# Placing the softmax denominator of an attention job at feed-forward group 12 of a chunk, where it was at group 10

**Profile.** One profiled execution on the slowest core, in us unless ns is written; L12 is line 12 of the kernel. 1 busy time (PEld: TensorE's weight loads), 2 busy tenths in 40 slices (PEclk: granted clock), 3 DMA queues, 4 the chain that ended last, 5 costly groups with the idle time before them and its releaser, 6 DMA issues.

```text
span 4368.3 us, 59970 instructions; the slowest of 8 cores (4352.0 to 4368.3 us)
## 1 busy us (share of the span) xinstructions
PE 4269.8 (98%) x20754; PEld 1828.1 (42%) x20754; DVE 1658.2 (38%) x2200; ACT 1609.3 (37%) x2164; POOL 447.5 (10%) x851
## 2 busy tenths in 40 slices
PE   7999999999999999999999999999999999999998
PEld 3444444444444444444444434344444444444443
DVE  4243543332434423323443343532435323323334
ACT  2324444333244433333322244443333433333332
POOL 1111011011010011011011101011010110011010
PEclk9999999999999999999999999999999999999999
DMA  9544434445554344344485534344355443444343
GB/s 168 94 82 66 68 57 74 65 64 85 126 97 89 58 77 69 63 70 71 93 156 97 85 59 71 55 69 74 66 87 126 65 77 67 63 71 75 64 70 97
DMA packets 146477, 352.70 MB, mean 81 GB/s; under 512 B 17416, under 2 KB 17544, under 8 KB 144656
## 3 DMA queue, kind: packets, MB, share of 16 engines
q0 software_dynamic: 121856, 297.92, 42.9%
q1 hardware_dynamic: 23472, 50.87, 3.8%
q10 hardware_dynamic: 864, 0.09, 0.0%
HBM read 629.90 MB, written 16.78 MB: 148 GB/s over the span
## 4 chain that ended last, share of the span: by engine, by line
PE 89%; issue 5%; DVE 4%; DMA 2%; DVEq 0%; SPq 0%; ACT 0%; ACTq 0%; POOLq 0%
PE pA L462 40%; PE pB L569 35%; PE pA L501 3%; PE pV L533 3%; PE pS L517 2%; DVE acc L868 2%; PE pS L432 1%; DMA ows<-ow 1%; PE pA L517 1%; PE pV L432 1%; DVE y L922 1%; PE pB L551 1%; DVE hl L875 1%; PE pS L402 1%; PE pV L408 1%
## 5 line engine op out<-in xcount | busy, mean ns | idle before, releaser
L569 PE MATMUL pB<-W,h 128*128 128x512 bf16 x8192 | 1854.0, 379 | 3.5 <-DVE y L918 2.2
L462 PE MATMUL pA<-xn,W 128*128 128x512 bf16 x8192 | 1799.5, 380 | 2.3 <-ACT xn L629 1.5
L922 DVE TENSOR_TENSOR y<-pB,y 128x512 f32<-128x512 f32 x960 | 658.0, 688 | 2251.1 <-PE pB L569 2250.6
L669 ACT ACTIVATE h<-pA,b1s 128x512 bf16<-128x512 f32 x1024 | 703.6, 687 | 1461.8 <-PE pA L462 1461.8
L569 PEld LDWEIGHTS pB<-W,h 128*128 128x128 bf16 x8192 | 770.0, 98 | 1035.0 <-issue 166.4
L462 PEld LDWEIGHTS pA<-xn,W 128*128 128x128 bf16 x8192 | 782.7, 98 | 943.1 <-issue 16.8
L868 DVE TENSOR_TENSOR acc<-acc,X 128x1024 f32<-128x1024 f32 x384 | 468.7, 1221 | 20.6 <-DVE acc L868 0.9
L706 ACT ACTIVATE X<-pS 128x1024 bf16<-128x1024 f32 x256 | 261.7, 1022 | 556.9 <-PE pS L519 542.1
L287 POOL DMA_DIRECT2D W<-w x512 | 270.2, 529 | 1586.3 <-PE pA L462 1553.6
L293 POOL DMA_DIRECT2D W<-w x256 | 135.4, 535 | 2132.4 <-PE pB L569 2132.4
L706 ACT ACTIVATE X<-pA 128x1024 bf16<-128x1024 f32 x256 | 260.4, 1017 | 0.0
(11 more groups left out here) (113 smaller groups left out, 1570.1 us busy)
## 6 DMA issues: line engine op xcount, KB each, us to landing
W<-w POOLq DMA_DIRECT2D x512, 256.0 KB, 4.4
W<-w POOLq DMA_DIRECT2D x256, 512.0 KB, 7.1
xt<-x SPq DMA_DIRECT2D x64, 256.0 KB, 4.2
out<-og SPq DMA_DIRECT2D x64, 256.0 KB, 2.8
xt<-x SPq DMA_DIRECT2D x24, 512.0 KB, 4.9
qws<-qw POOLq DMA_DIRECT2D x32, 256.0 KB, 4.3
ows<-ow POOLq DMA_DIRECT2D x7, 1024.0 KB, 10.7
y<-x SPq DMA_DIRECT2D x8, 512.0 KB, 16.0
```

Source lines behind the costliest of these rows:

```text
L462: mm = e.matmul(A[i % 2], W1[:, u, cc, :], xn[half][:, cc, ts * 512:(ts + 1) * 512], start=(cc == 0), stop=(cc == 7))
L569: mm = e.matmul(B[r % 2], h[:, u, t * 128:(t + 1) * 128], W2[:, dh, u, :], start=(u == 0), stop=(u == 7))
L669: e.activation(out=h[:, u, ts * 512:(ts + 1) * 512], in_=A[i % 2], func=AF.Gelu, bias=b1[:, uh * 8 + u, e_i:e_i + 1]).then_inc(s_h, 1)
L922: e.tensor_tensor(out=y[:, dh, t, :], in0=B[RG[gc, i] % 2], in1=y[:, dh, t, :], op=ALU.add).then_inc(s_y, 1)
```

**Timings so far.**

- median of the kernel before: 4370.7 us
- the profiled execution: time, span of its slowest core: 4370.16 us, 4368.3 us
- TensorE busy: 4269.8 us, 98% of the span
- VectorE busy: 1658.2 us, 38%
- ScalarE busy: 1609.3 us, 37%
- granted clock of the eight cores: 0.996 to 0.998
- chain that ended last: TensorE 89%, issue 5%, VectorE 4%, DMA 2%
- denominator matmul (L551) waited for the addition onto y (L922): 32.1 us in 48 waits, longest 1.1 us
- feed-forward group (L569) waited for that addition: 0.8 us in 2 waits
- score matmul (L517) waited for the gate logits (L950): 6.3 us in 4 waits

**Computes.**

```python
xn = _layernorm(x)
att = jnp.einsum('bhnd,bhmd->bhnm', q, k) * scale
att = jax.nn.softmax(att, axis=-1)
out = jnp.einsum('bhnm,bhmd->bhnd', att, v)      # then @ out_w.T + out_b
h = jax.nn.gelu(jnp.einsum('nd,edh->neh', xf, w1) + b1, approximate=False)
y = jnp.einsum('neh,ehd->ned', h, w2) + b2
out = (y * norm_g[:, None, None]).sum(axis=1)
x = x + s * silu(out)
```

**Modification.** In a chunk with at least one job, the denominator product of its first job stands after group 12 of the second product and no longer after group 10. ScalarE's inverse in chunks with two jobs moves from before exponential 10 to before exponential 12, VectorE's multiplication from before addition 11 to before addition 13, and the table of ring turns follows. The denominators at group 0 of a following chunk stay. In chunk 13 of each pass VectorE's list also holds small gate operations: that of step 11 waits for ScalarE's rstd of the gate (s_ga), which ScalarE's list has behind the inverse.

```diff
@@ ring_table
             if i == 0 and g in DEFER:
                 rd[DEFER[g]] = len(user)
                 user.append(("den", DEFER[g]))
-            if i == 10 and NJOB[g]:
+            if i == 12 and NJOB[g]:
                 rd[JB[g]] = len(user)
                 user.append(("den", JB[g]))
@@ tensor
-                    if nj and i == 10:
+                    if nj and i == 12:
                         denominators(JB[gc])
@@ scalar
-                    if k == k0 + 10:
+                    if k == k0 + 12:
                         inverse(n - 1)
@@ vector
-                    if nj and i == 11:
+                    if nj and i == 13:
                         job_out(JB[gc])
```

**Estimate beforehand.** The prediction took TensorE, busy 98% of the span, to bound the kernel. Losses of 24 + 7 + 13 = 44 us, taken as 42, gave 4412.5 us, range 4395 to 4425.

**Outcome.** New time over old: 1.0077, so slower.

| | before | changed |
|---|---|---|
| median of the undisturbed runs, both kernels run side by side | 4369.2 us | 4402.9 us |
| profiled execution: time, span | 4370.16, 4368.3 us | 4401.89, 4400.0 us |
| TensorE busy, share | 4269.8 us, 98% | 4275.9 us, 97% |
| ScalarE's logarithm (L689) idle ahead of the denominator | 321.5 us | 435.8 us |

The ratio is 1.0077, 95% interval 1.0064 to 1.0089: the kernel became 34 us slower, where 42 had been forecast. (Some executions of any kernel run at a lower clock on whole dies; medians and ratios here leave them out, which the 4370.7 us given above does not.)

The account below looks back on a forecast made before the run.

Parts of the forecast that it names:

- The wait at group 10 isn't saved in chunks with one job: Group 11 needs the same bank and waits just as long for addition 9, so the 36 chunks save nothing.
- The loss in 32 chunks with one job: Group 13 waits for addition 12 and starts at 1052.3, not 1051.55: 0.75 us lost each, 24 us in all.
- the latency of 0.26 us: From the end of addition 9 to the denominator's start in [rows 1]; also used from addition 12 to group 13.
- the 2 us taken off the sum for a sooner release: Sum of 44 us taken as 42, as a release may come a little sooner than 0.26 us.
- The loss in chunks with two jobs: 14 chunks: 0.3 to 0.5 us saved at addition 9, 0.9 lost at group 13; net 0.5 us, 7 in all.
- The loss in the four chunks 13: VectorE's step 11 waits for the gate's rstd behind the inverse, delaying group 13: 3.2 us each, 13 in all.
- The strongest case against: The denominator's wait is really for the split sum and vanishes two groups later: 4339 us; no separate chance given.

**Why the direction came true and the loss was forecast 8 us too large.**

The prediction said that nothing would be saved in chunks with one job and that three new losses would come: 24 us from the ring in 32 chunks with one job, 7 us in 14 chunks with two, 13 us in the four chunks 13 (the fourteenth chunk of each pass), 44 us in all, of which it took 42 (4412.5 us). Measured: 34 us slower, 4402.9 us. The three losses are there; the sizes of two were wrong, and a fourth was left out.

**The main cause** is that the denominator shares a ring of two PSUM banks with the feed-forward groups, whose results VectorE reads out of the bank in an addition each. Before, the denominator followed group 10, and group 11 behind it had a free bank, since TensorE had just waited for VectorE to catch up. Now it follows group 12. There TensorE isn't late, and the denominator occupies it for only 0.55 us before group 13 needs the bank of group 12, whose addition has barely begun: group 13 starts 1.08 us behind the denominator. In the four chunks 13 that addition also stands behind a gate operation that needs the denominator's inverse, and group 13 starts 3.64 us behind the denominator. With the denominator of the chunks with one job in another bank and the gate's rstd ahead of the inverse, everything else as late as in the changed kernel, the kernel took 4373.5 us: 31 of the 34 us came back. With the other bank alone it took 4380.5 us, with the gate's rstd ahead alone 4392.2 us.

**"The wait at group 10 isn't saved in chunks with one job": right.** Before, the denominator there waited 0.75 us for addition 9, which VectorE reaches only behind the split of the job's sum. The trace after the change has group 11 waiting 0.65 us for the same addition in these chunks. Whoever stood next in line inherited the wait.

**The loss in 32 chunks with one job, forecast at 0.75 us: right in kind, too large.** They became 0.33 to 0.51 us longer on the slowest core, 15.2 us together and not 24. The step that failed is the latency of 0.26 us from the end of an addition to the next matmul, read from a wait of the denominator before the change (addition 9 ended at 1046.74, the denominator began at 1047.00) and taken over for the feed-forward groups; the 2 us taken off the sum for a sooner release were not enough. After the change a feed-forward group in the same place starts 0.15 us after it (addition 9 ends at 1053.64, the first 0.68 us of a pair that began at 1052.96, and group 11 begins at 1053.79). That was counted wrongly twice: group 11 now starts 0.11 us sooner behind addition 9 than the denominator did, and group 13 starts 0.14 us and not 0.26 us behind addition 12. 0.75 less 0.11 and 0.12 is 0.52 us, and most of these chunks lost 0.50; several that lost less had waited 0.79 to 1.14 us before. With the denominator in a bank of its own these chunks lost nothing (-0.04 us each).

**The loss in chunks with two jobs, forecast at 0.5 us net: 0.36 us measured** in the twelve that aren't the first of a pass, 5 us and not 7 over 14. The same latency makes 0.1 us of the difference: group 13 began 0.15 us behind the end of addition 12 (382.72 - 382.57). With the change made in these chunks alone the twelve were 0.29 to 0.39 us longer, and the kernel took 4374.9 us. No run gave their denominator a bank of its own; that it is the ring there too is read from the trace, where their group 13 waits 0.83 us for the addition.

**The loss in the four chunks 13, forecast at 3.2 us each: right in its chain, short by the clock.** The chain is the denominator, its inverse and the gate's rstd on ScalarE, the gate multiplication and the addition on VectorE, then group 13. Where the clock stayed up these chunks were 3.07 us longer. But TensorE sits idle for 3.03 us there, and in 20 of 32 cases (four passes, eight cores) the granted clock was 0.50 around its return, the lower of its two levels, 1.2 and not 2.4 GHz. Such a chunk was 4.4 to 4.9 us longer: in one, the last 24 matmuls took 7.03 us where they take 5.34. This is the second step that failed: the prediction priced the wait and put what follows it at nothing. The mean over the cores is 20 x 1.7 / 8 = 4 us a run, and on the one core where it happened in all four passes, the slowest, the four chunks lost 18.6 us, more than the 32 other chunks with one job together. With the gate's rstd moved ahead of the inverse each chunk 13 lost 0.5 us, as any other, the clock stayed up, and the kernel took 4392.2 us.

The Trainium skill's page TensorE: Matmul & The Clock Gate (section "What's actually happening") describes the clock as a gate with two states and nothing between, set by a monitor that runs freely and doesn't start afresh with the kernel. The granted clock of 0.50 and 1.00 behind the same wait on two cores agrees with the two states, and that one wait of 3.03 us went with a drop and another didn't fits the free-running monitor; no run here tries that.

The addition of group 12 was held up, though TensorE had finished the group, because VectorE works through its list in order: in the trace VectorE sat idle for 3.42 us ahead of the gate multiplication, which waited for eight numbers per partition from ScalarE, while that addition stood behind it. The Trainium skill's page PSUM — Partial Sum Buffer, section "Engine vs sequencer instructions", says that the queues of ScalarE and VectorE are strict FIFO, and the trace agrees.

**The sum.** The terms with their measured sizes, 15 + 5 + 12 for the chain of the chunks 13 + 4 for the clock, make 36 us, close to the 34 of the timing; the first chunks of the passes move by a few microseconds either way between runs. Part of the forecast's closeness is luck: its three losses added up to 44 us where the same three measure 32, and the clock, which it left out, brought 4 of these 12 us back. The strongest case against, that the wait was for the split sum and would vanish, didn't come true: on TensorE it was for the bank of group 9 and stayed.

**What to carry to other kernels.**

Where a ring of buffers serves two kinds of content, moving a short one shifts the turn of everything behind it: ask which reader the next long one will then wait for, and compare the length of the short one (0.55 us) with the time its neighbour takes to be read (1.0 us from where group 12 has gone out to the end of its addition). A wait in the list belongs to a bank, not to the line that shows it; when that line moves, look at who comes next. And before an operation is put later on one engine, follow its result through the lists of all the engines once: here a small gate operation in VectorE's list cost, with the clock, 18.6 of the 35 us on the slowest core.

**What the runs showed of the hardware.**

Around the end of a wait of 3.03 us (3.24 and 3.40 us in two cases) the granted TensorE clock was 0.50 for some 8 matmuls in 20 of 32 cases, and the chunk took some 1.7 us longer by it; one of the two longer waits went without a drop. After a wait of 1.2 us at the same place, with the denominator in a bank of its own, it fell in none of 32 cases, nor after one of 0.46 us with the gate's rstd moved ahead. From the end of an addition on VectorE to the first matmul that had waited for it went 0.14 to 0.15 us for a full 128 x 128 feed-forward matmul, and 0.26 us for a denominator matmul with 64 columns of weights; what makes the difference (another wait in front of it, or the form of the matmul) wasn't tried.
